# New orders of loads and engine steps in a cross-attention and feed-forward kernel

### Which function is being tuned?

```python
# x: (4, 2048, 512), ctx_1024: (4, 128, 512), all float32; 16 heads of 32
def xattn(q, k, v):
    qp, kp, vp = q @ w_q.T + b_q, k @ w_k.T + b_k, v @ w_v.T + b_v
    attn = softmax(einsum('bhtd,bhsd->bhts', heads(qp), heads(kp)) * 32 ** -0.5)
    ctx = einsum('bhts,bhsd->bhtd', attn, heads(vp))
    return ctx.transpose(0, 2, 1, 3).reshape(bsz, t, 512) @ out_w.T + out_b
def ffn(x):
    return tanh(x @ weight @ aux_weight1 @ aux_weight2 + bias)
x = x + xattn(layernorm(x), ctx_1024, ctx_1024)
x = x + ffn(layernorm(x))
```

### Which lines change?

Only the two tables change; no instruction is added or taken away. The loads start with x and wk, and w0 and w1 come behind them. TensorE computes the keys and the transposes of x before the fold, the first queries and scores before the values, and has scores and transposes mostly in pairs. Of the weight halves, 7 low halves go from GpSimd to VectorE and some high halves change between ScalarE and VectorE; ScalarE copies 17 of the 32 transposed probability blocks where it copied 21, VectorE 15 where it copied 11; ScalarE places 12 of the 16 key blocks where it placed 8, VectorE 4 where it placed 8; GpSimd does `xnorm.1.1`, `xnorm.3.1`, `ynorm.1.1` and `ynorm.3.1`, which VectorE did.

```diff
--- before.py
+++ after.py
@@ -60,62 +60,63 @@
 
 
 LOADS = """
-w0.0 w1.0 x0 wk.0 ctx wk.1 wk.2 wk.3 w1.1 w0.1 w0.3 w1.2 bk wv.1 w0.2 w1.3 wv.3 wv.2 wv.0 wo.0 wq.1 wq.3 wq.2 wq.0
-w2.0 w2.2 bv wo.2 bq w2.3 x3 w2.1 bo bf wo.3 x1 x2 wo.1
+x0 wk.0 ctx wk.1 wk.2 wk.3 w0.0 w1.0 bk w1.1 w0.1 w1.2 w0.2 bq w0.3 w1.3 wq.1 wq.0 wq.3 wq.2 wv.2 wv.0 w2.3 wv.1 bo
+wv.3 w2.1 w2.2 w2.0 wo.3 x1 bv bf wo.0 wo.2 wo.1 x3 x2
 """
 ORDER = {
     "tensor": """
-        WH.0.0 W.0.0 K.0.0 K.0.1 XT.0.0 K.0.2 XT.0.1 WH.0.1 K.0.3 W.0.1 KT.0.0 WH.0.2 WH.0.3 W.0.2 W.0.3 V.0.0 Q.0.0
-        Q.0.1 Q.0.2 S.0.0 Q.0.3 S.0.1 W.1.0 S.0.2 W.1.1 S.0.3 XT.1.0 S.0.4 XT.1.1 T.0.0 W.1.2 S.0.5 T.0.1 Q.1.0 T.0.2
-        Q.1.1 T.0.3 Q.1.2 S.0.6 X.0.0 S.0.7 Q.1.3 T.0.4 XT.2.0 T.0.5 X.0.1 XT.2.1 S.1.0 W.1.3 S.1.1 Q.2.0 S.1.2 X.0.2
-        T.0.6 S.1.3 T.0.7 Q.2.1 T.1.0 Q.2.2 X.0.3 S.1.4 T.1.1 S.1.5 O.0.0 T.1.2 S.1.6 T.1.3 X.1.0 S.1.7 O.0.1 S.2.0
-        Z.0.0 T.1.4 S.2.1 T.1.5 Q.2.3 X.1.1 T.1.6 S.2.2 T.1.7 X.1.2 Z.0.1 S.2.3 F.0.0 T.2.0 X.1.3 S.2.4 T.2.1 S.2.5
-        T.2.2 XT.3.0 O.1.0 X.2.0 XT.3.1 S.2.6 T.2.3 S.2.7 O.1.1 T.2.4 Q.3.0 T.2.5 X.2.1 Q.3.1 S.3.0 T.2.6 X.2.2 T.2.7
-        S.3.1 Q.3.2 S.3.2 X.2.3 Q.3.3 S.3.3 Z.1.0 T.3.0 S.3.4 T.3.1 F.0.1 S.3.5 T.3.2 S.3.6 T.3.3 X.3.0 O.2.0 S.3.7
-        T.3.4 O.2.1 T.3.5 F.1.0 X.3.1 T.3.6 Z.1.1 T.3.7 X.3.2 F.1.1 X.3.3 O.3.0 Z.2.0 O.3.1 Z.2.1 F.2.0 Z.3.0 F.2.1
-        Z.3.1 F.3.0 F.3.1 F.3.2
+        K.0.0 XT.0.0 XT.0.1 K.0.1 K.0.2 K.0.3 WH.0.0 KT.0.0 W.0.0 WH.0.1 W.0.1 WH.0.2 WH.0.3 W.0.2 W.0.3 Q.0.0 Q.0.1
+        Q.0.2 Q.0.3 S.0.0 S.0.1 V.0.0 S.0.2 S.0.3 W.1.0 W.1.1 XT.1.0 S.0.4 XT.1.1 S.0.5 T.0.0 T.0.1 Q.1.0 Q.1.1
+        T.0.2 T.0.3 S.0.6 S.0.7 X.0.0 W.1.2 T.0.4 T.0.5 S.1.0 X.0.1 S.1.1 Q.1.2 T.0.6 T.0.7 Q.1.3 S.1.2 S.1.3 X.0.2
+        W.1.3 XT.2.0 XT.2.1 S.1.4 S.1.5 T.1.0 X.0.3 T.1.1 Q.2.0 Q.2.1 Q.2.2 S.1.6 X.1.0 S.1.7 T.1.2 T.1.3 O.0.0
+        Q.2.3 S.2.0 S.2.1 T.1.4 T.1.5 O.0.1 S.2.2 Z.0.0 S.2.3 X.1.1 T.1.6 T.1.7 F.0.0 X.1.2 S.2.4 S.2.5 T.2.0 T.2.1
+        XT.3.0 XT.3.1 X.1.3 T.2.2 T.2.3 O.1.0 X.2.0 S.2.6 S.2.7 O.1.1 Q.3.0 Q.3.1 Q.3.2 T.2.4 Z.0.1 S.3.0 S.3.1
+        T.2.5 F.0.1 Z.1.0 X.2.1 S.3.2 S.3.3 T.2.6 T.2.7 X.2.2 Q.3.3 F.1.0 X.2.3 T.3.0 T.3.1 S.3.4 S.3.5 O.2.0 S.3.6
+        T.3.2 T.3.3 Z.1.1 S.3.7 X.3.0 O.2.1 F.1.1 X.3.1 T.3.4 T.3.5 T.3.6 X.3.2 T.3.7 Z.2.0 X.3.3 O.3.0 O.3.1 F.2.0
+        Z.2.1 Z.3.0 F.2.1 Z.3.1 F.3.0 F.3.1 F.3.2
 """,
     "scalar": """
-        hi.w0.0 hi.wk.0 hi.ctx.0 hi.wk.1 hi.wk.2 hi.wk.3 hi.w1.1 xhi.0.0 hi.w0.3 xhi.0.1 hi.w1.2 hi.wv.1 hi.w0.2
-        hi.w1.3 khi.0.0 hi.wv.3 kph.0.6 kph.0.2 kph.0.4 hi.wv.0 kph.0.1 hi.wq.1 hi.wq.3 kpl.0.5 kpl.0.3 fhi.0.0
-        kph.0.7 fhi.0.1 hi.w2.2 fhi.0.2 kph.0.5 fhi.0.3 qhi.0.0 hi.w2.3 qhi.0.1 qhi.0.2 exp.0.0 qhi.0.3 exp.0.1
-        fhi.1.0 hi.wo.1 exp.0.2 fhi.1.1 xhi.1.0 exp.0.3 xhi.1.1 copy.0.0 fhi.1.2 copy.0.1 exp.0.4 qhi.1.0 exp.0.5
-        qhi.1.1 copy.0.3 qhi.1.2 chi.0.0 exp.0.6 qhi.1.3 exp.0.7 chi.0.1 xhi.2.0 copy.0.5 xhi.2.1 exp.1.0 fhi.1.3
-        exp.1.1 qhi.2.0 chi.0.2 exp.1.2 qhi.2.1 copy.0.7 exp.1.3 chi.0.3 copy.1.0 copy.1.1 qhi.2.2 exp.1.4 exp.1.5
-        copy.1.2 copy.1.3 exp.1.6 exp.1.7 chi.1.0 zhi.0.0 copy.1.4 exp.2.0 copy.1.5 chi.1.1 exp.2.1 copy.1.6 exp.2.2
-        chi.1.2 exp.2.3 zhi.0.1 qhi.2.3 copy.2.0 tanh.0.0 chi.1.3 copy.2.2 xhi.3.0 exp.2.4 exp.2.5 xhi.3.1 copy.2.3
-        exp.2.6 exp.2.7 chi.2.0 copy.2.4 qhi.3.0 copy.2.5 chi.2.1 qhi.3.1 copy.2.6 exp.3.0 chi.2.2 exp.3.1 qhi.3.2
-        exp.3.2 qhi.3.3 exp.3.3 zhi.1.0 chi.2.3 exp.3.4 tanh.0.1 copy.3.2 exp.3.5 copy.3.3 exp.3.6 exp.3.7 chi.3.0
-        chi.3.1 tanh.1.0 zhi.1.1 copy.3.7 chi.3.2 chi.3.3 tanh.1.1 zhi.2.0 zhi.2.1 zhi.3.0 tanh.2.0 zhi.3.1 tanh.2.1
-        tanh.3.0 tanh.3.1 tanh.3.2
+        hi.ctx.0 hi.wk.1 hi.wk.2 hi.wk.3 hi.w0.0 hi.w1.0 xhi.0.0 xhi.0.1 hi.w1.1 khi.0.0 kph.0.3 kph.0.2 kpl.0.6
+        kpl.0.0 kph.0.0 hi.w0.3 hi.w1.3 kpl.0.1 hi.wq.1 kph.0.1 kpl.0.2 kph.0.5 kpl.0.4 hi.wq.2 fhi.0.0 fhi.0.1
+        fhi.0.2 fhi.0.3 kpl.0.3 kph.0.7 qhi.0.0 qhi.0.1 hi.wv.3 hi.w2.3 hi.w2.2 hi.w2.0 exp.0.0 exp.0.1 qhi.0.2
+        qhi.0.3 hi.wo.3 exp.0.2 exp.0.3 fhi.1.0 fhi.1.1 hi.wo.1 xhi.1.0 xhi.1.1 copy.0.1 copy.0.0 exp.0.4 exp.0.5
+        qhi.1.0 qhi.1.1 chi.0.0 exp.0.6 exp.0.7 copy.0.4 copy.0.5 fhi.1.2 exp.1.0 exp.1.1 chi.0.1 qhi.1.2 qhi.1.3
+        copy.0.7 chi.0.2 exp.1.2 exp.1.3 fhi.1.3 copy.0.6 xhi.2.0 xhi.2.1 chi.0.3 copy.1.0 exp.1.4 exp.1.5 qhi.2.0
+        qhi.2.1 qhi.2.2 exp.1.6 exp.1.7 qhi.2.3 exp.2.0 exp.2.1 chi.1.0 zhi.0.0 chi.1.1 copy.1.6 exp.2.2 exp.2.3
+        chi.1.2 copy.2.0 tanh.0.0 copy.2.1 chi.1.3 xhi.3.0 xhi.3.1 exp.2.4 exp.2.5 copy.2.2 exp.2.6 exp.2.7 qhi.3.0
+        chi.2.0 qhi.3.1 qhi.3.2 zhi.0.1 copy.2.5 exp.3.0 exp.3.1 zhi.1.0 chi.2.1 tanh.0.1 chi.2.2 exp.3.2 exp.3.3
+        qhi.3.3 chi.2.3 tanh.1.0 copy.3.0 exp.3.4 exp.3.5 exp.3.6 zhi.1.1 copy.3.2 exp.3.7 chi.3.0 chi.3.1 copy.3.4
+        copy.3.5 tanh.1.1 chi.3.2 copy.3.7 chi.3.3 zhi.2.0 zhi.2.1 tanh.2.0 zhi.3.0 zhi.3.1 tanh.2.1 tanh.3.0
+        tanh.3.1 tanh.3.2
 """,
     "vector": """
-        hi.w1.0 lo.w1.0 xstat.0.0 lo.ctx.0 lo.wk.1 xnorm.0.0 lo.wk.2 xnorm.0.1 hi.w0.1 lo.w0.1 xlo.0.0 xlo.0.1
-        kbias.0.0 lo.wv.1 lo.w0.2 lo.w1.3 klo.0.0 hi.wv.2 kpl.0.7 kpl.0.1 kpl.0.2 hi.wo.0 kpl.0.4 kpl.0.6 kpl.0.0
-        kph.0.3 lo.wq.1 hi.wq.2 hi.wq.0 lo.wq.2 hi.w2.0 flo.0.0 kph.0.0 flo.0.1 vals.0.0 hi.wo.2 flo.0.2 flo.0.3
-        qlo.0.0 hi.w2.1 qlo.0.1 max.0.0 qlo.0.2 hi.wo.3 max.0.1 rec.0.0 lo.wo.3 xstat.1.0 rec.0.1 max.0.2 flo.1.0
-        qlo.0.3 xnorm.1.0 rec.0.2 xnorm.1.1 max.0.3 flo.1.1 xlo.1.0 max.0.4 xstat.2.0 rec.0.3 xlo.1.1 max.0.5
-        xnorm.2.0 flo.1.2 xnorm.2.1 copy.0.2 rec.0.4 xstat.3.0 qlo.1.0 rec.0.5 qlo.1.1 max.0.6 qlo.1.2 max.0.7 clo.0.0
-        rec.0.6 copy.0.4 qlo.1.3 xnorm.3.0 xnorm.3.1 max.1.0 xlo.2.0 rec.0.7 xlo.2.1 clo.0.1 max.1.1 flo.1.3 rec.1.0
-        max.1.2 rec.1.1 copy.0.6 max.1.3 clo.0.2 qlo.2.0 rec.1.2 qlo.2.1 max.1.4 clo.0.3 max.1.5 rec.1.3 qlo.2.2
-        rec.1.4 res.0.0 rec.1.5 ystat.0.0 max.1.6 max.1.7 ynorm.0.0 rec.1.6 res.0.1 max.2.0 rec.1.7 max.2.1 clo.1.0
-        zlo.0.0 ystat.0.1 rec.2.0 clo.1.1 ynorm.0.1 max.2.2 rec.2.1 copy.1.7 max.2.3 rec.2.2 clo.1.2 arg.0.0 rec.2.3
-        zlo.0.1 qlo.2.3 copy.2.1 clo.1.3 max.2.4 max.2.5 xlo.3.0 rec.2.4 res.1.0 rec.2.5 max.2.6 xlo.3.1 max.2.7
-        ystat.1.0 rec.2.6 ynorm.1.0 res.1.1 clo.2.0 ystat.1.1 rec.2.7 qlo.3.0 clo.2.1 max.3.0 qlo.3.1 copy.2.7 max.3.1
-        rec.3.0 clo.2.2 max.3.2 rec.3.1 qlo.3.2 max.3.3 rec.3.2 copy.3.0 qlo.3.3 max.3.4 rec.3.3 copy.3.1 zlo.1.0
-        clo.2.3 arg.0.1 rec.3.4 max.3.5 max.3.6 res2.0.1 rec.3.5 res.2.0 rec.3.6 max.3.7 copy.3.4 ystat.2.0 ynorm.1.1
-        res.2.1 rec.3.7 ystat.2.1 clo.3.0 copy.3.5 arg.1.0 clo.3.1 copy.3.6 zlo.1.1 clo.3.2 arg.1.1 ynorm.2.0 clo.3.3
-        res.3.0 zlo.2.0 ynorm.2.1 ystat.3.0 res.3.1 zlo.2.1 ynorm.3.0 ystat.3.1 arg.2.0 ynorm.3.1 zlo.3.0 arg.2.1
-        zlo.3.1 res2.2.1 arg.3.0 res2.3.0 arg.3.1 arg.3.2 res2.3.1 res2.3.2
+        xstat.0.0 hi.wk.0 xnorm.0.1 lo.ctx.0 xnorm.0.0 lo.wk.1 lo.wk.2 lo.wk.3 kbias.0.0 xlo.0.0 xlo.0.1 hi.w0.1
+        lo.w1.1 klo.0.0 hi.w1.2 lo.w1.2 hi.w0.2 lo.w0.2 kph.0.4 lo.w0.3 kpl.0.5 lo.w1.3 kpl.0.7 hi.wq.0 lo.wq.1
+        lo.wq.0 hi.wq.3 lo.wq.3 hi.wv.2 lo.wq.2 flo.0.0 flo.0.1 hi.wv.1 flo.0.2 flo.0.3 kph.0.6 hi.wv.0 lo.wv.0
+        qlo.0.0 qlo.0.1 max.0.0 max.0.1 lo.w2.0 hi.w2.1 lo.w2.2 rec.0.0 xstat.1.0 qlo.0.2 max.0.2 max.0.3 qlo.0.3
+        rec.0.1 rec.0.2 xnorm.1.0 vals.0.0 flo.1.0 flo.1.1 rec.0.3 xlo.1.0 xlo.1.1 max.0.4 max.0.5 xstat.2.0 hi.wo.2
+        copy.0.2 copy.0.3 xnorm.2.0 rec.0.4 rec.0.5 max.0.6 max.0.7 qlo.1.0 qlo.1.1 rec.0.6 clo.0.0 rec.0.7 max.1.0
+        max.1.1 xnorm.2.1 lo.wo.3 xstat.3.0 clo.0.1 flo.1.2 max.1.2 max.1.3 rec.1.0 rec.1.1 qlo.1.2 qlo.1.3 lo.wo.1
+        hi.wo.0 clo.0.2 rec.1.2 rec.1.3 flo.1.3 max.1.4 xlo.2.0 xlo.2.1 max.1.5 rec.1.4 copy.1.1 clo.0.3 qlo.2.0
+        rec.1.5 qlo.2.1 qlo.2.2 max.1.6 max.1.7 copy.1.2 res.0.0 ystat.0.0 copy.1.3 rec.1.6 max.2.0 max.2.1
+        ynorm.0.0 rec.1.7 qlo.2.3 copy.1.4 clo.1.0 copy.1.5 zlo.0.0 max.2.2 max.2.3 xnorm.3.0 clo.1.1 rec.2.0
+        rec.2.1 res.0.1 rec.2.2 rec.2.3 copy.1.7 clo.1.2 arg.0.0 max.2.4 max.2.5 clo.1.3 res2.0.0 ystat.0.1 xlo.3.0
+        xlo.3.1 ynorm.0.1 res.1.0 ystat.1.0 max.2.6 ynorm.1.0 max.2.7 copy.2.3 res.1.1 rec.2.4 rec.2.5 rec.2.6
+        qlo.3.0 qlo.3.1 copy.2.4 qlo.3.2 max.3.0 rec.2.7 zlo.0.1 max.3.1 ystat.1.1 clo.2.0 zlo.1.0 clo.2.1 arg.0.1
+        max.3.2 max.3.3 copy.2.6 rec.3.0 res2.0.1 clo.2.2 copy.2.7 rec.3.1 rec.3.2 rec.3.3 arg.1.0 qlo.3.3 copy.3.1
+        max.3.4 max.3.5 clo.2.3 max.3.6 max.3.7 copy.3.3 rec.3.4 rec.3.5 res.2.0 zlo.1.1 rec.3.6 rec.3.7 ystat.2.0
+        clo.3.0 clo.3.1 arg.1.1 ynorm.2.0 copy.3.6 clo.3.2 res2.1.1 res.2.1 ystat.2.1 clo.3.3 zlo.2.0 res.3.0
+        ystat.3.0 ynorm.3.0 ynorm.2.1 res.3.1 ystat.3.1 arg.2.0 zlo.2.1 zlo.3.0 res2.2.0 arg.2.1 zlo.3.1 arg.3.0
+        arg.3.1 arg.3.2 res2.3.1 res2.3.2
 """,
     "gpsimd": """
```

(14 more changed lines are left out.)

### What does the profiler show before the change?

How to read it: one execution, slowest core, us unless ns; L and a number is a source line. 1 busy time by engine, 2 the same in 40 slices (tenths; PEclk the granted TensorE clock), 3 DMA queues, 4 the chain that set the end, 5 groups by cost and what they waited for, 6 DMA issues and landing times.

```text
span 170.1 us, 3130 instructions; the slowest of 8 cores (168.0 to 170.1 us)
## 1 busy us (share of the span) xinstructions
PE 153.1 (90%) x984; PEld 127.2 (75%) x984; DVE 134.0 (79%) x261; ACT 112.7 (66%) x387; POOL 86.1 (51%) x83
## 2 busy tenths in 40 slices
PE   6849998299939998999999999999999999899990
PEld 6527785299829987888879779787897886588890
DVE  0789999999999799977687869887799597358562
ACT  4075699346846698978988998877998545211421
POOL 8459385689787673782264544433424354112300
PEclk9996999879987999999999999999999999999999
DMA  6799999970000000000000001000000100110113
GB/s 139 230 298 339 346 332 279 294 276 4 0 0 4 0 0 0 6 0 2 0 4 0 0 6 64 0 0 4 0 0 6 62 0 0 61 62 4 62 64 123
DMA packets 6784, 13.05 MB, mean 77 GB/s; under 512 B 880, under 2 KB 1136, under 8 KB 6768
## 3 DMA queue, kind: packets, MB, share of 16 engines
q1 hardware_dynamic: 6768, 12.85, 23.7%
HBM read 10.75 MB, written 2.10 MB: 76 GB/s over the span
## 4 chain that ended last, share of the span: by engine, by line
PE 56%; DVE 26%; issue 6%; DMA 5%; ACT 2%; SPq 1%; DVEq 1%; POOL 0%; ACTq 0%
PE ps L604 33%; PE ps L699 8%; PE ps L713 6%; PE ps L728 5%; DMA wk_raw<-in_wk_t 5%; PE ps L627 4%; DVE q L532 4%; DVE xn L293 2%; DVE w_hi L272 2%; DVE neg_max L509 2%; DVE wo_hi L272 2%; DVE w_lo L277 2%; DVE keys L286 2%; DVE w_lo L487 1%; DVE st L556 1%
## 5 line engine op out<-in xcount | busy, mean ns | idle before, releaser
L406 POOL TENSOR_TENSOR probs<-probs,rden 128x512 f32<-128x512 f32 x32 | 33.9, 1060 | 36.8 <-DVE rden L514 36.8
L436 ACT ACTIVATE probs<-ps,neg_max 128x128 f32<-128x128 f32 x128 | 45.4, 374 | 8.3 <-DVE neg_max L509 6.6
L436 ACT ACTIVATION_READ_ACCUMULATOR probs<-ps,neg_max 128x1 f32 x128 | 27.1, 211 | 0.0
L509 DVE TENSOR_REDUCE neg_max<-ps 128x4 f32<-128x512 f32 x32 | 21.6, 684 | 4.9 <-PE ps L699 4.5
L604 PE MATMUL ps<-xn_t,wq_hi 128*128 128x256 f32 x128 | 21.9, 297 | 3.6 <-POOL wq_lo L277 3.6
L699 PE MATMUL ps<-keys,q 128*128 128x256 f32 x128 | 22.4, 298 | 0.0
L604 PEld LDWEIGHTS ps<-xn_t,wq_hi 128*128 128x128 f32 x128 | 18.2, 200 | 4.8 <-issue 4.8
L699 PEld LDWEIGHTS ps<-keys,q 128*128 128x128 f32 x128 | 18.2, 193 | 2.2 <-issue 1.6
L459 ACT ACTIVATE q<-ps,b_q 64x256 fp32r<-64x256 f32 x32 | 15.1, 472 | 7.1 <-PE ps L604 5.9
L713 PE MATMUL ps<-ident,probs 128*128 128x128 f32 x128 | 19.5, 275 | 0.0
L604 PE MATMUL ps<-wo_hi,ctx_o 128*128 128x512 f32 x64 | 17.8, 399 | 0.6 <-ACT ctx_o L444 0.6
(11 more groups left out here) (108 smaller groups left out, 322.7 us busy)
## 6 DMA issues: line engine op xcount, KB each, us to landing
w_raw<-in_w SPq DMA_DIRECT2D x8, 256.0 KB, 9.8
x_sb<-in_x SPq DMA_DIRECT2D x4, 512.0 KB, 13.0
out_y<-work SPq DMA_DIRECT2D x7, 256.0 KB, 2.1
w_raw<-in_w_t SPq DMA_DIRECT2D x4, 256.0 KB, 8.7
wk_raw<-in_wk_t SPq DMA_DIRECT2D x4, 256.0 KB, 7.8
wv_raw<-in_wv_t SPq DMA_DIRECT2D x4, 256.0 KB, 9.3
wo_raw<-in_wo_t SPq DMA_DIRECT2D x4, 256.0 KB, 12.2
wq_raw<-in_wq_t SPq DMA_DIRECT2D x4, 256.0 KB, 10.0
```

Source lines behind the costliest of these rows:

```text
L406: nc.gpsimd.tensor_tensor(probs[:, c % 2, s], probs[:, c % 2, s], rden[:, n].unsqueeze(2).to_broadcast([P, HG, KEYS]), ALU.mult).then_inc( ...
L436: last = nc.scalar.activation(probs[:, c % 2, s, h], ps[:, SCORE_BANKS[s], h * KEYS:(h + 1) * KEYS], ACT.Exp, bias=neg_max[:, n, h:h + 1], ...
L509: nc.vector.tensor_reduce(neg_max[:, n], by_head(ps[:, SCORE_BANKS[n % SUB]]), AX.X, ALU.max, negate=True).then_inc(max_done, 1)
```

### What were the times without the change?

| | |
|---|---|
| median of 3 runs | 173.02 us (172.19 to 174.22) |
| profiled execution, its own time | 171.91 us |
| its span, slowest core | 170.1 us |
| TensorE busy | 153.1 us (90%) |
| VectorE busy | 134.0 us (79%) |
| ScalarE busy | 112.7 us (66%) |
| GpSimd busy | 86.1 us (51%) |
| DMA | 13.05 MB, most of it in the first 40 us |

### What was predicted before the run?

After about 60 us TensorE was taken as the bound, so gains lie ahead: 0.7 us at the second fold plus 1.8 us from 46 to 60 us make 2.5, from 173.0 to 170.5 us (range 166.8 to 174.9).

### Did it help?

The edit saved 4.0% of the run time.

| | before | changed |
|---|---|---|
| median | 173.12 us (172.19 to 174.22, 4 runs) | 166.30 us (165.80 to 166.58, 4 runs) |
| ratio | | 0.960 (95% interval 0.954 to 0.966) |
| profiled execution: time, span | 171.91, 170.1 us | 166.58, 164.8 us |
| TensorE, VectorE busy | 153.1, 134.0 us | 150.7, 125.5 us |

The change makes the kernel 4.0% faster, 6.8 us by the medians and 5.3 us by the two profiled executions; the one of before was 1.2 us faster than its median, so the traces hold 5.3 us of the difference. In some executions the cores of one die are granted a lower clock, about 0.83, and the time is 13 to 16 us longer; the medians here leave them out.

A forecast was written before the change was run, and what follows sets the result against it.

The forecast's parts named there:

- The start of the first queries: In the head, behind the keys and the fold: first queries near 29.5 us instead of 33.47, 4 us earlier.
- The first maximum: In the head, from VectorE's list of steps: first maximum at about 37.5 us instead of 40.41.
- The second fold: At 41.61 us before: starts only some 0.7 us earlier, as 3.2 us of value products now come behind the first scores.
- Half of the loss from 46 to 60 us: TensorE's 2.34 us idle and about 1.4 us of slow clock there: half of 3.7 us goes, 1.8 us won.
- The way to a slower kernel: VectorE overloaded by seven low halves and four copies; TensorE waits some 3 us when dense: 176 us; slower by over 1% 0.20.
- The dense stretch: Behind about 60 us, TensorE busy 19.26 of 20 us: no product taken away, so it keeps its length or loses some.

### Why was the prediction wrong?

**Main cause.** Before, VectorE's list of steps sets the pace of the first 50 us: the chain of waits runs through VectorE alone from the landing of x at 8.50 us to tile 1's transposes at 50.54 us. Two parts of the change make VectorE finish sooner what the first queries need. The new loads let it start on x at 4.62 us, and five low halves that GpSimd made go to VectorE, so that fewer of VectorE's own steps stand beside a GpSimd subtraction. With the old loads put back under the changed steps the kernel took 169.58 us, 3.3 us more than the changed kernel's 166.30; with the five low halves given back to GpSimd it took 168.0 us, 1.7 us more; with both put back 171.22 us. So 4.9 of the 6.8 us hang on these two, most of it in the head: the first queries start at 29.91 us with both and at 33.95 without. What is left, 1.3 us against the 172.5 us of the kernel before beside that run, belongs to the new order of the steps and the rest of the split. Neither part helps under the old order: the changed loads under the old steps took 179.91 us against 172.5, and the same five halves moved in the old order 174.91 against 173.31.

**The start of the first queries: right.** It was put at 29.5 us, behind the keys and the fold (the product of w0 and w1), and came at 29.91. The fold's products ended in time, but TensorE still waited 1.16 us there for VectorE's last low half of wq, where the forecast had no wait. The first maximum, put at 37.5 us, came at 36.30.

**The second fold (that product times w2): near by luck, and not the same point of work.** It was forecast 0.7 us earlier and started 0.76 us earlier (40.85 us against 41.61). The forecast set the values, now in front of it, against queries that start earlier: 3.2 us against 4, measured 2.75 against 3.56. It left out that two more scores now stand in front of it, 0.94 us in the chain of waits and some waiting beside them. It also left out that the kernel before, behind its wait of 3.79 us, had a granted clock of 0.83 from 30 to 40 us where the changed one has 1.00: what both do between the first queries and the second fold took 8.14 us before and takes 6.83 us now. The two nearly cancel. With the two scores done, the head was really 1.7 us ahead there.

**Half of the loss from 46 to 60 us: the term that was mis-sized.** The forecast was that of 2.34 us of idle time and about 1.4 us of slow clock only half would go, 1.8 us, because more independent work stands between scores and transposes. All of it went: TensorE is busy 14.00 of 14 us at a clock of 1.00, and across this place its lead at equal work grows from 1.6 to 5.8 us, 4.2 us. (The slow clock there shows on only two of the 8 cores of the kernel before, but these are the slowest two.) So the gain of 5.3 us in the traces is about 1.6 us up to this place, 4.2 across it, 1.1 in the dense stretch and 1.5 lost in the tail, where the forecast had 0.7 and 1.8.

What takes this wait away is the new order of the steps. With the old loads and the five low halves put back, the head is as late as before, and TensorE still does not wait for tile 1's x: it is busy 14.00 of 14 us, at a clock of 1.00. In the old order the wait was not one badly placed step: with the two steps that stood in front of tile 1's x moved a little behind it, the old kernel took 174.5 us, and a new wait of 2.62 us for VectorE came in place of the old one. From the first queries TensorE now comes to tile 1's transposes in 16.5 us (29.91 to 46.41), with the values among its work; before it came to them in 14.7 us and stood (33.47 to 48.20). The half of tile 1's x that they begin with is ready 15.4 us behind the first queries (45.30) instead of 16.9 (50.40); the other half is GpSimd's work now. So it is there before TensorE is. Which of these moves is needed was not tried.

**The way to a slower kernel: its premise fell.** It said that seven more low halves and four more copies would overload VectorE. VectorE has these, and is busy 125.5 us instead of 134.0. Its ten high-half casts took 10.6 us; the twelve of the changed kernel take 5.6 us, because fewer stand beside a GpSimd subtraction (0.42 us alone, up to 1.5 beside one). Half as many key placements save 4.1 us, and four normalising steps given to GpSimd 4.6 us; against this the seven more low halves cost 4.9 us and the four more copies 2.7. The Trainium skill, page "SBUF — State Buffer", section "Who interferes with whom", says that a VectorE copy or cast in a two-port mode and a GpSimd instruction exclude each other for the whole instruction, whichever starts first, and that a VectorE instruction with two SBUF inputs contends with GpSimd's reads. This case's trace agrees that both kinds are slowed (0.42 us against 1.49 for the cast, 0.68 against 1.75 for the subtraction).

**The dense stretch: it kept its length in most places, but not only.** The forecast was that the part behind 60 us can only keep or lose. The changed order of that part behind the old head took 174.8 us against 173.4, so alone it wins nothing. In the changed kernel the lead at equal work still grows from 5.8 us after 36 us of work to 6.9 after 60, about 52 to 76 us in time: TensorE is busy 20.00 of 20 us from 60 to 80 us, where it was 19.26, with VectorE as full as before (17.66 us against 17.54). In the tail 1.5 us are lost again; TensorE idles 1.29 us in 140 to 160 us instead of 0.58.

**What stays open.** The medians differ by 6.8 us, the two profiled executions by 5.3; the traces cannot say where the other 1.5 us lie. The changed head with the old order behind it took 169.4 us; whether it lost its 3 us to the old order or to the place where the two orders were joined was not separated.

### What carries over to other kernels?

When several waits of the busiest engine point at one other engine, look at how far behind that engine's whole list is: here two steps moved a little way back turned a wait of 2.34 us into one of 2.62 us elsewhere. Independent products placed in front of such a wait can fill it, as the values may do here. An order of loads and an order of steps are one decision: the loads that win 3.3 us with the right list lose 7.4 us with the wrong one. When work moves from GpSimd to VectorE, count what VectorE's casts gain by running alone, and check which of its steps stand beside what GpSimd still does.

### What did the runs show of the hardware?

A VectorE cast of 128x512 from float32 to float32r takes 0.42 us alone and up to 1.5 us beside a GpSimd instruction; casts of 32x512, the key placements, are hit as hard (0.42 us alone, four in 3.71 us beside subtractions). A VectorE subtraction of two SBUF tiles goes from 0.68 to 1.75 us, and GpSimd's own from 1.29 to 1.64. With five subtractions given to GpSimd, VectorE was relieved of 3.4 us of steps, and its others, up to the last low half of wq, took 4.4 us longer. TensorE's early start was worth nothing: the changed kernel began its first product 4.3 us later than before (11.05 us against 6.78) and ended its last 5.1 us earlier (161.02 against 166.12).
